# Where TensorE issues the second-layer expert products, and the head's variance ahead of B and C

**Profile.** How to read it: one execution, slowest core, us unless ns; L and a number is a source line. 1 busy time by engine, 2 the same in 40 slices (tenths; PEclk the granted TensorE clock), 3 DMA queues, 4 the chain that set the end, 5 groups by cost and what they waited for, 6 DMA issues and landing times.

```text
span 6450.8 us, 52614 instructions
## 1 busy us (share of the span) xinstructions
PE 5074.9 (79%) x13698; PEld 1760.2 (27%) x13698; DVE 5205.2 (81%) x5531; ACT 4216.1 (65%) x6801; POOL 3394.1 (53%) x2532
## 2 busy tenths in 40 slices
PE   4678787787787887877877878878778778788788
PEld 1122222222222222222222222222222222222223
DVE  5888888878888888888788888888888888888883
ACT  4666666766666666667666666666666666666664
POOL 3655555555555555555555555455555555555550
PEclk7789888988988988899988889889899988899889
DMA  6866666666666666666666666666666666666661
GB/s 172 236 191 185 186 190 188 197 184 179 194 194 191 192 182 190 191 191 195 187 180 189 193 193 192 180 185 196 193 196 187 184 188 196 190 190 187 189 191 31
DMA packets 365988, 1200.65 MB, mean 186 GB/s; under 512 B 69056, under 2 KB 70112, under 8 KB 365432
## 3 DMA queue, kind: packets, MB, share of 16 engines
q1 hardware_dynamic: 365688, 1197.29, 63.1%
HBM read 1113.13 MB, written 83.89 MB: 186 GB/s over the span
## 4 chain that ended last, share of the span: by engine, by line
PE 35%; DVE 28%; ACT 20%; issue 12%; DMA 3%; POOL 1%; SPq 1%; DVEq 0%; ACTq 0%; POOLq 0%
PE ga L398 24%; DVE pa L811 12%; DVE hy L780 7%; ACT pa L595 5%; PE gd L418 4%; PE py L390 4%; ACT L704 3%; ACT L717 3%; DMA dd<-spill 2%; ACT hc L590 2%; DVE za L828 2%; PE py L387 2%; ACT ge L710 1%; DVE hc L818 1%; DVE tn_s L845 1%
## 5 line engine op out<-in xcount | busy, mean ns | idle before, releaser
L960 POOL TENSOR_TENSOR dd<-dd,bs 128x512 f32<-128x512 f32 x2048 | 2746.2, 1352 | 2007.5 <-DMA dd<-spill 1999.2
L811 DVE TENSOR_TENSOR_SCAN pa<-pa,state,dd 128x512 f32<-128x512 f32 x2048 | 2573.4, 1276 | 359.4 <-ACT pa L595 345.8
L398 PE MATMUL ga<-tn_s,w_s 128*128 128x512 f32 x2048 | 1141.3, 694 | 457.9 <-ACT hc L573 174.1
L595 ACT ACTIVATE pa<-dd,small_s 128x512 f32<-128x512 f32 x2048 | 1338.0, 685 | 75.2 <-DMA dd<-spill 41.3
L780 DVE TENSOR_TENSOR hy<-pa,cs 128x1024 f32<-128x1024 f32 x1024 | 1246.6, 1217 | 171.9 <-PE py L390 154.1
L418 PE MATMUL gd<-hc,w_s 128*128 128x512 f32 x2048 | 1013.2, 630 | 0.0
L585 ACT ACTIVATE state<-pa 128x2 f32<-128x2 f32 x1024 | 173.2, 169 | 931.8 <-DVE hy L780 930.0
L398 PE MATMUL ga<-xs_s,wx_s 128*128 128x512 f32 x1024 | 551.1, 687 | 235.9 <-ACT gl L640 218.9
L390 PE MATMUL py<-hy,red_s 128*32 128x512 f32 x4096 | 622.3, 681 | 126.5 <-DVE hy L780 126.5
L398 PEld LDWEIGHTS ga<-tn_s,w_s 128*128 128x128 f32 x2048 | 402.7, 212 | 1070.3 <-issue 411.8
L418 PEld LDWEIGHTS gd<-hc,w_s 128*128 128x128 f32 x2048 | 394.8, 201 | 621.3 <-issue 621.3
(11 more groups left out here) (131 smaller groups left out, 5870.9 us busy)
## 6 DMA issues: line engine op xcount, KB each, us to landing
dd<-spill SPq DMA_DIRECT2D x2048, 384.0 KB, 4.3
dd<-spill SPq DMA_DIRECT2D x2048, 128.0 KB, 4.8
spill<-v SPq DMA_DIRECT2D x128, 512.0 KB
xn_s<-in_x SPq DMA_DIRECT2D x32, 512.0 KB, 8.1
x_s<-in_x SPq DMA_DIRECT2D x32, 512.0 KB, 6.3
out_y<-fin_s SPq DMA_DIRECT2D x64, 256.0 KB, 5.7
w_s<-in_w SPq DMA_DIRECT2D x2, 2048.0 KB
hy<-in_taps SPq DMA_DIRECT2D x1, 256.0 KB
```

Source lines behind the costliest of these rows:

```text
L398: ins = mm(bank_[:], w, r, start=(k == 0), stop=(k == len(pieces) - 1))
L595: f(pa[:, u % 4, :], dd[:, u % SLOTS, 0, :], ACT.Exp, scale=col("A", group(u)[2])).then_inc(sem["exp"], 1)
L811: nc.vector.tensor_tensor_scan(pa[:, u % 4, :], pa[:, u % 4, :], dd[:, u % SLOTS, 1, :], state_at(n if i % PER_IMAGE else None), ALU.mult, ...
L960: tt(at, at, bs[:, c % 2, :], ALU.mult).then_inc(sem["bx"], 1)
```

**Old kernel.**

| | before |
|---|---|
| median of 3 runs | 6457.1 us (6455.78 to 6460.35) |
| profiled execution, its own time | 6452.58 us |
| span of its profile | 6450.8 us |
| VectorE busy | 5205.2 us (81%) |
| TensorE busy | 5074.9 us (79%) |
| ScalarE busy | 4216.1 us (65%) |
| GpSimd busy | 3394.1 us (53%) |
| mean granted TensorE clock | 0.887 |
| chain that ended last | PE 35%, DVE 28%, ACT 20%, issue 12%, DMA 3% |

**Task.**

```
x = x + conv(ln_c(x))              # conv: layer norm, mamba on 4 channel chunks, fc1, gelu, fc2, W_out, silu
t = tokens(x)
n = ln_t(t)
h_e = gelu(n @ w1[e] + b1[e])      # e = 0..7
t = t + n + sum_e combine[:, e] * (h_e @ w2[e] + b2[e])
mamba:  h = a_t * h + b_t ; y = sum_n h * c_t      # 16 states for each of 128 channels, 4096 steps
```

**Modification.** The products of half 0 are issued in chunk 3 (units 13 to 15) and chunk 0 (units 0 to 9), those of half 1 in chunk 1 (units 2 to 13) and chunk 2 (units 0 and 1). The products that stood behind the last unit of chunk 1 and chunk 3, around the last `reduce`, are gone from there. The bias of half 1 moves from unit 8 to unit 2 of chunk 1. The head's variance product `hvar` is issued in unit 5 of chunk 1, ahead of B and C, and read by ScalarE in unit 7. The gate row of expert 2 (`bc`) moves from unit 9 to unit 7 of chunk 3. The number of products is the same.

```diff
-WEIGH_AT = {4: 0, 5: 1, 9: 2, 11: 3}
+WEIGH_AT = {4: 0, 5: 1, 7: 2, 11: 3}
...
-DOWN_SLOTS = [1, 2, 3, 4, 7, 8, 9, 10]
-DOWN_3 = [13, 13, 13]
-DOWN_1 = [8, 9, 10, 11, 12]
-DOWN_2 = [0, 1, 1, 2, 4]
+DOWN_3 = [13, 13, 14, 15, 15]
+DOWN_0 = [0, 0, 1, 1, 3, 3, 4, 4, 7, 8, 8, 9]
+DOWN_1 = [2, 2, 7, 8, 8, 9, 9, 10, 11, 12, 12, 13, 13]
+DOWN_2 = [0, 0, 1, 1]
...
-            1: ["hmean", "wout0", "wout1", "X", "Z", "B", "hvar", "C", "mean", "DT", "tvar"],
+            1: ["hmean", "wout0", "wout1", "X", "Z", "hvar", "B", "C", "mean", "DT", "tvar"],
...
+                def downs(m, first, slots, u):
+
+                    for k, at in enumerate(slots):
+                        if at == u:
+                            down(m, first + k)
+
...
-                        if c == 0 and on(2, i) and u in DOWN_SLOTS:
-                            down(0, DOWN_SLOTS.index(u) + 8)
-                        if c == 3 and on(1, i) and u in DOWN_3:
-                            for k in range(DOWN_3.count(u)):
-                                down(0, DOWN_3.index(u) - 1 + k)
-                        if c == 1 and on(2, i) and u in DOWN_1:
-                            down(1, DOWN_1.index(u) - 1)
-                        if c == 2 and on(2, i) and u in DOWN_2:
-                            for k in range(DOWN_2.count(u)):
-                                down(1, 16 - len(DOWN_2) + DOWN_2.index(u) + k)
+                        if c == 3 and on(1, i):
+                            downs(0, -1, DOWN_3, u)
+                        if c == 0 and on(2, i):
+                            downs(0, len(DOWN_3) - 1, DOWN_0, u)
+                        if c == 1 and on(2, i):
+                            downs(1, -1, DOWN_1, u)
+                        if c == 2 and on(2, i):
+                            downs(1, len(DOWN_1) - 1, DOWN_2, u)
...
-                        if c == 1 and on(-1, i) and u == 6:
+                        if c == 1 and on(-1, i) and u == 5:
                             pe.wait_ge(*after("head_sq", i, 0))
                             to_act(c, "hvar", [(mean256_s[:], sq2[:, k, :]) for k in range(KT)])
...
-                    if c == 1 and on(2, i):
-                        for n in range(len(DOWN_1) - 1, 6):
-                            down(1, n)
                     if on(0, i):
                         reduce(c, 3)
-                    if c == 1 and on(2, i):
-                        for n in range(6, 16 - len(DOWN_2)):
-                            down(1, n)
-                    if c == 3 and on(1, i):
-                        for n in range(len(DOWN_3) - 1, 8):
-                            down(0, n)
...
-                        if c == 1 and on(-1, i) and u == 8:
+                        if c == 1 and on(-1, i) and u == 7:
                             rstd(1, "hvar", "head_add", "rstd_h")
```

**Effect.** Change in run time: -1.4%.

| | before | after |
|---|---|---|
| median | 6458.73 us (4 runs) | 6377.56 us (4 runs) |
| ratio, 95% interval | | 0.9861 (0.9831 to 0.9892) |
| profiled execution, its own time | 6452.58 us | 6363.32 us |
| span | 6450.8 us | 6361.5 us |
| VectorE busy | 5205.2 us (81%) | 5265.3 us (83%) |

One of the four executions of after, 8706.39 us at a granted clock of 0.786, is left out of the ratio, while the median counts it. The change makes the kernel 1.4% faster: 89 us of span, 2.8 us for each of the 32 rounds.

The account below looks back on a forecast made before the run. VectorE, carrying the scans, was taken to set the pace; 1.7 + 3.5 + 2.5 - 1.1 = 6.6 us a round, expected 3.8 us, in 32 rounds 122 us, giving 6335 us, range 6255 to 6425.

Parts of the forecast that it names:

- The wait of 4.92 us for the output sum of half 0: Chunk 0, ahead of scan 13: issuing half 0's last product earlier ends this VectorE wait, counted as 1.7 us a round.
- Two more products ahead of the last reduction of chunk 3: End of chunk 3: two products of 0.89 us each against a slack of 1.25 us, counted as 0.5 us lost.
- The mean was to come earlier: Chunk 1: with the variance between B and C, the centring's 3.50 us wait for the mean goes, counted as 3.5 us.
- the cost of the variance: ScalarE in chunk 1: the head's variance ahead of two exponentials was to cost some 0.6 us a round.
- The last reduction was to gain 2.5 us: End of chunk 1: two products of 2.68 us leave, cutting the gating's 3.03 us wait, counted as 2.5 us.
- the discount: Whole round: 6.6 us cut to 3.8 us, as VectorE then meets waits on exponentials and loads that were hidden.
- The way to a slower kernel: Chunk 1: seven low-clock products hold the mean back 2 us more; with 1.1 us lost, some 6550 us; slower 0.09.

**Why the prediction was right in the total and wrong in its parts.**

The words first. The head of a tile is its normalisation ahead of the scans, the tail the one ahead of the experts; the centring subtracts the mean there. The gating is VectorE's product that reads the last reduction of a chunk, and X the product of eight instructions on TensorE that starts the input of a later chunk. Scan 10 is the scan of unit 10 of chunk 1. Stretches within a round are means over 27 rounds of each trace.

The main cause of the measured outcome is half 1, the products for the second half of the output channels: of its sixteen products eleven stood around the last reduction of chunk 1, two between the tail's variance and that reduction, nine between it and chunk 2's output projection and router; the change leaves four there, all behind the reduction, and the other twelve run inside chunk 1. With this part alone the kernel took 6366.13 us, 0.984 of the time before, as much as the whole change (0.986). The head's variance aside, the rest of the change adds nothing that can be measured: with the variance put back behind B and all else changed the time was 0.984 too; the gate row of expert 2 was moved in no run alone. Both places have to be cleared. With the two products only moved behind the reduction, the gating came 1.44 us earlier, the projection stood behind eleven products, and the time was that of before (ratio 1.0). With the others spread and two products put ahead of the reduction, the gating waited 2.9 us a round more than with half 1 alone, and the time was 1.0019 of before; some 1.3 us of that is the tail's variance, which ran in 3.34 us and not in 2.05 as TensorE idled longer ahead of it.

Point by point, as the prediction put it:

- The wait of 4.92 us for the output sum of half 0 was to bring 1.7 us a round, as exponentials behind the gelus would take over the rest. The mechanism was right: scans wait 3.2 us a round for exponentials in chunk 0, where they waited for none, and chunk 0 became 1.45 us shorter. But these gains are nearly all paid back elsewhere: with half 0 alone placed anew the kernel took 6455.9 us (0.9986). Two more products ahead of the last reduction of chunk 3 were priced at 0.5 us; from unit 10 of chunk 2 to the gating at the end of chunk 3 the round became 0.8 us longer (0.9 with half 0 alone, 0.3 with half 1 alone).
- The mean was to come earlier and save 3.5 us, as C, a product ahead of it on TensorE, was no longer to wait until ScalarE had read the product B. The centring's wait did vanish, and between scan 10 and the tail's centring 3.05 us were gained (the wait of 3.50 us was one round's; the mean is 2.88). But the tail's centring comes only 1.37 us earlier. The failed step is the size of the cost of the variance: the prediction counted 0.6 us, from no row, for its logarithm and exponential on ScalarE, but scan 10, which waits for exponentials behind them, came 1.7 us later, 1.4 us of which went when the variance was put back. And the variance's earlier place was hardly needed for the mean: with the variance behind B the centring came 1.07 us earlier all the same.
- The last reduction was to gain 2.5 us with two products gone. From the centring to the gating 1.28 us were gained (2.65 at the gating less the 1.37 from the centring). The reduction started 1.9 us behind the end of the tail's variance and now starts at once, but it takes 1.49 us in place of 1.10, and the variance starts 0.2 us later. The prediction left the clock out: TensorE idles 3.73 us ahead of the tail's variance and runs it slowly, 2.99 us, as in the kernel before (2.99 us after 3.49 us of idle); there the two products stood between it and the reduction, and now the reduction itself follows at the low clock. With half 1 alone, where TensorE idles 1.01 us, the variance takes 2.05 us and the reduction 1.09, and this stretch gained 2.6 us.
- Chunk 2 was not in the sum, and lost 1.0 us between the gating and unit 10. With the products gone from its start TensorE idles 2.1 us on average ahead of X, and in 12 of 27 rounds X takes over 4 us; before it idled 0.37 us, and X took 3.67 us in every round. The whole loss lies in these rounds: the 15 with a fast X take 26.8 us for the stretch, as before, the 12 with a slow one 29.0.
- The prediction put the total at 3.8 us a round of the 6.6 counted, on the ground that VectorE would meet waits on exponentials and loads. It was 2.8 us by the span, and 6377.56 us lies inside the range, in part by luck: the discount stood for other losses than those found. Waits on exponentials did grow (by 91 us over the run), those on loads did not: the scans' wait on GpSimd, which works behind the loads, was 13.4 us and is 12.6. The rest went to the reductions: products with C waited 54 us more for them, and in chunk 2 the wait is 5.7 us a round where X is slow and 3.0 where it is fast (2.7 before).
- The way to a slower kernel, seven products at the low clock ahead of the mean, did not occur: the seven ran at some 0.9 us each, and the mean's wait is gone.

The step that failed is thus to price the moved products by the waits that they end, and to leave out what they did where they stood: the eleven around the last reduction delayed two different readers, the nine behind it filled the time in which TensorE now idles ahead of X, and the two ahead of it ran at the low clock that now falls on the reduction. That the variance's earlier place costs time in all is not shown (0.9861 with it, 0.9842 without, the intervals overlap); its three effects are (scan 10 later by 1.4 us, the centring earlier by 0.3, the gating later by 1.1). What sets in which rounds X is slow stays open; with products put back at units 2 and 4 of chunk 2 it stayed at 12 of 27 rounds, with 2.7 us of idle ahead of X on average.

**What to carry to other kernels.**

Work on an engine that isn't the bottleneck has a price where it stands between a producer and the bottleneck's next input; list every such reader behind the place, since clearing one moves the queue ahead of the next. Before filler work is taken out of a stretch, look at what the engine does there without it: here waits of 2.75 and 3.91 us were followed by products at a granted clock of 0.54 and 0.63. A long wait of the pacing engine is worth only what is left when the other inputs of its next operations are checked: here 4.9 us shown on one operation were worth 0.14% of the time, 0.3 us a round.

**What the runs showed of the hardware.**

TensorE's clock can fall in waits of a few microseconds, and a product behind the wait may then lose more than the wait itself (6.75 us in place of 3.67 behind 2.75 us). Three windows of the kernel after: the columns are the stretch, its length, busy time of PE, weight loads, DVE, ACT and POOL, the granted clock, DMA share, GB/s.

```profile
2489.05:2495.80 6.75, 6.75 (x9) 2.90 (x10) 4.50 (x7) 1.06 (x2) 2.72 (x3) 0.54 0.69 220
...
3068.10:3071.20 3.10, 3.08 (x5) 1.29 (x6) 3.10 (x11) 0.55 (x1) 3.10 (x3) 0.59 0.78 229
3073.70:3077.40 3.70, 3.68 (x9) 1.78 (x10) 3.70 (x7) 1.08 (x2) 2.74 (x3) 1.00 0.61 188
```

The first and the third are X of chunk 2, the same eight instructions: 6.75 us at a granted clock of 0.54, close to the level of 1.2 GHz, after an idle stretch of 2.75 us, and 3.67 us at 1.00, 2.4 GHz, after one of 1.06 us. The second lies just ahead of the third: there first-layer products ran at 0.59, behind an idle stretch of 2.00 us, and the clock was back up for X. So it is in all 27 rounds of after: some product between the router and X is slow, ten times the first eight instructions of the first layer (some 5.3 us in place of 3.7), ten times the next four (2.9 to 3.7 us in place of 2.0), twelve times X, and in five rounds the first eight and X. Only a slow X delays VectorE: with a fast one, the stretch from the gating to unit 10 of chunk 2 takes 26.8 us, as before. In the kernel before, the first eight were slow in one round of 27, and nothing else. Across the kernels X over 4 us occurs in none of 27 rounds where the mean idle ahead of it is 0.37, 0.37 and 0.10 us, and in 8 to 26 of 27 where it is 2.1 to 2.75 us. The Trainium skill, "TensorE: Matmul & The Clock Gate", section "HAM oscillation — how this bites in real kernels", tells of a kernel in which each wait for data lets the clock fall, so that the next products start cold. The trace agrees in part, with 6.75 against 3.67 us: not every wait does it here, and the waits are on ScalarE and not on a DMA.

VectorE's busy time rose by 60 us with the same instructions. Among the operations that take longer are the head's centring (in sum 92.1 to 102.2 us), the tail's (61.8 to 68.9) and the addition of the projection (44.4 to 52.2); no run isolates the reason.
